# A second attention block moved to the first block's score scheme: stacked high and low parts, scores computed twice, maxima as contraction rows

**Profiler page.** How to read it: one execution, slowest core, us unless ns; L and a number is a source line. 1 busy time by engine, 2 the same in 40 slices (tenths; PEclk the granted TensorE clock), 3 DMA queues, 4 the chain that set the end, 5 groups by cost and what they waited for, 6 DMA issues and landing times.

```text
span 326.7 us, 7016 instructions; the slowest of 8 cores (323.1 to 326.7 us)
## 1 busy us (share of the span) xinstructions
PE 285.7 (87%) x2240; PEld 196.2 (60%) x2240; DVE 179.9 (55%) x512; ACT 184.4 (56%) x581; POOL 123.2 (38%) x318
## 2 busy tenths in 40 slices
PE   0187688899999999999899889999999999999995
PEld 0043344456555655566455578779777787777673
DVE  4413555466766666667664343332566656655773
ACT  8033345565666665566567521333877777777771
POOL 3563311354566555664553369003232033033000
PEclk9999879999999999999999979999999999999999
DMA  5804642455544333334430000000000000000000
GB/s 152 249 5 102 142 103 54 112 120 127 124 103 96 69 71 69 70 73 94 91 69 6 2 0 6 2 0 2 2 2 9 3 13 10 3 11 12 0 13 23
DMA packets 28005, 18.10 MB, mean 55 GB/s; under 512 B 2912, under 2 KB 26336, under 8 KB 27968
## 3 DMA queue, kind: packets, MB, share of 16 engines
q1 hardware_dynamic: 27968, 17.64, 23.7%
HBM read 6.16 MB, written 0.66 MB: 21 GB/s over the span
## 4 chain that ended last, share of the span: by engine, by line
PE 64%; POOL 10%; DVE 9%; issue 6%; DMA 5%; SPq 3%; ACT 1%; POOLq 0%; DVEq 0%; ACTq 0%
PE bank L1423 5%; PE bank L1420 5%; PE bank L719 5%; PE bank L1436 4%; PE bank L681 4%; PE bank L692 4%; PE bank L1022 3%; DVE negmax_a L562 3%; PE bank L1473 3%; DMA X<-in_x 3%; PE bank L708 3%; PE bank L656 3%; POOL h_a L231 2%; POOL xg_a L226 2%; PE bank L1395 2%
## 5 line engine op out<-in xcount | busy, mean ns | idle before, releaser
L562 DVE TENSOR_REDUCE negmax_a<-bank 128x4 f32<-128x512 f32 (+1 forms) x80 | 53.4, 670 | 27.8 <-PE bank L692 27.0
L495 ACT ACTIVATE pT_a<-bank 128x512 f32<-128x512 f32 (+1 forms) x80 | 47.8, 599 | 25.1 <-PE bank L708 25.1
L1208 ACT ACTIVATE p_l<-bank,negmax_l 128x116 f32<-128x116 f32 (+1 forms) x128 | 44.7, 355 | 7.7 <-DVE negmax_l L1274 6.4
L487 ACT ACTIVATE turned_a<-bank 128x512 fp32r<-128x512 f32 (+1 forms) x48 | 24.9, 529 | 40.3 <-PE bank L681 40.3
L1274 DVE TENSOR_REDUCE negmax_l<-bank 96x2 f32<-96x256 f32 (+1 forms) x64 | 26.2, 410 | 28.4 <-PE bank L1420 15.4
L692 PE MATMUL bank<-kB_a,turned_a 128*128 128x512 f32 x80 | 40.1, 508 | 0.9 <-DVE negmax_a L562 0.9
L719 PE MATMUL bank<-pT_a,vpad_a 128*32 128x128 f32 (+1 forms) x640 | 33.9, 285 | 0.0
L708 PE MATMUL bank<-qB_a,turned_a 128*128 128x512 f32 (+1 forms) x80 | 29.6, 402 | 0.9 <-DMA qB_a<-mT_a 0.9
L719 PEld LDWEIGHTS bank<-pT_a,vpad_a 128*32 128x32 f32 (+1 forms) x640 | 12.6, 108 | 21.0 <-issue 17.9
L1208 ACT ACTIVATION_READ_ACCUMULATOR p_l<-bank,negmax_l 128x1 f32 (+1 forms) x128 | 25.1, 196 | 0.0
L1155 POOL COPY xpad_l<-X 128x160 f32<-128x160 f32 x8 | 2.6, 322 | 53.2 <-PE bank L1473 53.2
(11 more groups left out here) (181 smaller groups left out, 663.1 us busy)
## 6 DMA issues: line engine op xcount, KB each, us to landing
kB_a<-turned_a SPq DMA_DIRECT2D x64, 80.0 KB, 2.2
qB_a<-turned_a SPq DMA_DIRECT2D x64, 80.0 KB, 2.2
last_pack_sb<-in_last_pack SPq DMA_DIRECT2D x4, 340.0 KB, 3.6
ff_pack_sb<-in_ff_pack SPq DMA_DIRECT2D x4, 320.0 KB, 3.2
VEC<-in_vectors SPq DMA_DIRECT2D x1, 640.0 KB, 11.2
out<-yt_l SPq DMA_DIRECT2D x8, 80.0 KB, 1.6
qB_a<-mT_a SPq DMA_DIRECT2D x32, 10.0 KB
self_pack_sb<-in_self_pack SPq DMA_DIRECT2D x1, 480.0 KB, 6.8
```

The source lines that it names most:

```text
L487: act.activation(blocks.turned[:, j % T_BUFS, a:b, :], bank[:, 0:128 * (b - a)].rearrange("p (g n) -> p g n", n=N), ACT.Copy).then_inc(tur ...
L495: act.activation(pT[0:keys(j), n % RING, :], T[n % 2][0:keys(j), :], ACT.Exp, scale=scale).then_inc(p_ready, 1)
L562: dve.tensor_reduce(negmax[:, j % 2, 4 * g:4 * g + 4], src, AX.X, ALU.max, negate=True).then_inc(s_reduced, 1)
L1208: last = act.activation(p[0:rows, u, c, at:at + cols], S[c % 2][0:rows, at:at + cols], ACT.Exp, bias=negmax[0:rows, m:m + 1], accum_out=su ...
```

**Starting point.**

| | before |
|---|---|
| median of 3 runs | 329.08 us (328.76 to 344.66) |
| the profiled execution, its own time | 328.42 us |
| its span on the slowest core (core 2) | 326.7 us |
| TensorE matmul busy | 285.7 us, 87% |
| ScalarE busy | 184.4 us, 56% |
| VectorE busy | 179.9 us, 55% |
| GpSimd busy | 123.2 us, 38% |
| chain that ended last, by engine | PE 64%, POOL 10%, DVE 9% |

**Computes.**

```python
enc, ca = context[:, :116], context[:, 116:]              # 116 keys; 4 tokens of 96 channels
hs = mha(x @ Wq, enc @ Wk, enc @ Wv)                       # main attention: 128 queries, 116 keys
ca_q1 = einsum('btc,th->bch', ca, Wq_ca)[:, indices, :]    # 96 distinct queries, spread to 128 rows
ca_hs1 = mha(ca_q1, x, x)                                  # branch: 96 queries, 128 keys
ca_hs2 = mha(ca_hs1 @ Wq, ca @ Wk_ca, ca @ Wv_ca)          # last branch: 4 keys
out = (hs + ca_hs2) @ Wout + b_out + x
```

**Change tried.** Scores are made from float32r (rounded) operands. Queries and keys are split into a high and a low part, stacked along the contraction (60 of 64 rows for a head, two heads to 128), and transposed on TensorE (turn_stack). Each score is computed twice: once with queries on the output partitions, for the maxima only, and once with keys there. For the second pass the negated maxima, split in two parts as well, are transposed, copied, and put by DMA into two contraction rows (maxima), so that the exponential on ScalarE needs no bias and its output is already in the layout that the product with the values wants. A column of ones in the padded values gives the sums; the numerators are copied, transposed, divided per head, and transposed back. The branch is done in the same way with block-masked operands (k1B, caB) that GpSimd makes. For the last branch, values times Wout are formed once ahead (tensor_values_out), so project_out adds the branch as a third matmul and weighted2 and add_branch go. Stages -4 to -2 of the old prologue become single steps placed between the first block's last feed-forward tiles.

The core of the diff follows; of the removed lines none are shown, they are the functions of the same names above, and "..." marks what is left out.

```diff
...
+        def maxima(j):
+            sp.wait_ge(mT_ready, j + 1)
+            sp.wait_ge(qB_loaded[j % 2], loads(j, 2 * 16))
+            for s in range(2):
+                to = qB[3 * DL + s:3 * DL + s + 1, j % 2, :, :, :].rearrange("p g r n -> p (g r) n").bitcast(F32)
+                sp.dma_start(to, mT[2 * HL * s:2 * HL * s + HL, j % 2, :]).then_inc(max_loaded[j % 2], 16)
+            sp.wait_ge(caB_ready, j + 1)
+            for s in range(2):
+                to = caB[CAK + s:CAK + s + 1, j % 2, :, :].bitcast(F32)
+                sp.dma_start(to, mT[2 * HL * s + HL:2 * HL * s + 2 * HL, j % 2, 0:C]).then_inc(max1_loaded[j % 2], 16)
...
+    def high_halves(act, j):
+        act.wait_ge(projected, j + 1)
+        if j >= 1:
+            act.wait_ge(turned, 3 * j)
+        act.activation(parted(ks, slice(0, 2)), headed(KV[:, 0:D]).broadcast_to([NE, HL, 2, DL]), ACT.Copy)\
+           .then_inc(high_ready, 1)
+        act.activation(parted(qs, slice(0, 3, 2)), headed(QK[:, 0:D]).broadcast_to([N, HL, 2, DL]), ACT.Copy)\
+           .then_inc(high_ready, 1)
+        act.activation(k1s[:, 0:64].rearrange("p (k n) -> p k n", k=2), QK[:, D:D + 32].unsqueeze(1).broadcast_to([N, 2, 32]),
+                       ACT.Copy).then_inc(high_ready, 1)
...
+        def exps(j, n):
...
+            rows, cols = (NE, 4 * N) if n < 2 else (N, 4 * C)
+            act.activation(pT[0:rows, f % RING, 0:cols], T[f % 2][0:rows, 0:cols], ACT.Exp, scale=scale).then_inc(p_ready, 1)
...
         def order(i, at):
+            at(exps, i, 0)
+            at(exp2, i - 1)
+            at(copy_turned_at, i + 2, K_PART)
+            at(exps, i, 1)
+            at(copy_turned_at, i + 2, Q_PART)
+            at(copy_p2T, i - 1)
+            at(exps, i, 2)
+            at(copy_turned_at, i + 2, K1_PART)
+            at(exps, i, 3)
+            at(copy_num, i)
+            at(copy_num1, i)
+            at(high_halves_at, i + 3)
+            at(copy_hsT, i)
+            at(copy_hs1T, i)
...
         def order(i, at):
+            at(reduce_max, i + 1, 0)
+            at(divide2, i - 1)
             if i == -1:
+                between(dve, 0)
+            at(reduce_max, i + 1, 1)
             at(reduce_max, i + 1, 2)
+            if i == -1:
+                between(dve, 1)
+            at(reduce_max, i + 1, 3)
+            at(copy_xT_at, i + 3)
+            at(result, i - 1)
+            at(copy_max, i + 1)
+            at(divide, i)
             at(divide1, i)
+            at(low_halves_at, i + 3)
             at(less_max2, i)
...
+    def project(pe, j):
+        pe.wait_ge(xT_ready, j + 1)
+        if j >= 2:
+            pe.wait_ge(mT_ready, j - 1)
+        pe.matmul(KV, M.ctxT[:, j, 0:NE], wkv, start=True, stop=True)
+        for t in range(2):
+            last = pe.matmul(QK, xT[:, N * t:N * t + N], wqa[t], start=(t == 0), stop=(t == 1))
+        last.then_inc(projected, 1)
...
+    def turn_stack(pe, j, part):
...
+        if part == K1_PART:
+            last = pe.transpose(TURN[0:CAR, 0:N], k1s[:, 0:CAR].bitcast(F32), M.ident[:, :])
+        else:
+            stack, n = ((ks, NE), (qs, N))[part]
+            for g in range(PAIRS):
+                src = stack[:, 2 * g:2 * g + 2, :].rearrange("p h c -> p (h c)").bitcast(F32)
+                last = pe.transpose(TURN[:, n * g:n * g + n], src, M.ident[0:n, 0:n])
+        last.then_inc(turned, 1)
...
+        def scores(j, n):
+            f = 4 * j + n
+            if f < 2:
+                pe.wait_ge(ffn.f_ready, 2 * FT - 1)
             else:
+                pe.wait_ge(s_reduced, f - 1)
             if n == 0:
+                pe.wait_ge(turned_copied, 3 * j + Q_PART + 1)
+                pe.wait_ge(kB_loaded[j % 2], loads(j, 2 * 16))
+            if n == 2:
+                pe.wait_ge(k1B_ready, j + 1)
+                pe.wait_ge(ca_ready, 1)
+            if n < 2:
+                for g in (2 * n, 2 * n + 1):
+                    last = pe.matmul(S[n % 2][:, 256 * (g % 2):256 * (g % 2) + 256], qd[:, j % 2, g, :],
+                                     kB[:, j % 2, g, :, :].rearrange("p r n -> p (r n)"), start=True, stop=True)
             else:
+                heads = slice(4 * (n - 2), 4 * (n - 2) + 4)
+                last = pe.matmul(S[n % 2][0:C, :], cad[:, j, :], k1B[:, heads, :].rearrange("p r n -> p (r n)"),
+                                 start=True, stop=True)
             last.then_inc(s_done, 1)
...
+        def turn_max(j):
+            pe.wait_ge(parts_ready, 2 * (j + 1))
...
+            pe.transpose(maxT_ps, parts[:, :, :].rearrange("p s n -> p (s n)").bitcast(F32), M.ident[:, :])\
+              .then_inc(max_turned, 1)
...
+        def scores_turned(j, n):
+            f = 4 * j + n
+            if f < 2:
+                pe.wait_ge(ffn.f_ready, 2 * FT)
+            else:
+                pe.wait_ge(p_ready, f - 1)
+            if n == 0:
+                pe.wait_ge(max_loaded[j % 2], loads(j, 2 * 16))
+            if n == 2:
+                pe.wait_ge(max1_loaded[j % 2], loads(j, 2 * 16))
+            if n < 2:
+                for g in (2 * n, 2 * n + 1):
+                    last = pe.matmul(T[f % 2][0:NE, 256 * (g % 2):256 * (g % 2) + 256], kd[:, j % K_BUFS, g, :],
+                                     qB[:, j % 2, g, :, :].rearrange("p r n -> p (r n)"), start=True, stop=True)
+            else:
+                heads = slice(4 * (n - 2), 4 * (n - 2) + 4)
+                last = pe.matmul(T[f % 2][:, 0:4 * C], k1d[:, j % K_BUFS, :],
+                                 caB[:, j % 2, heads, :].rearrange("p r n -> p (r n)"), start=True, stop=True)
+            last.then_inc(t_done, 1)
...
+        def turn_num(j):
+            pe.wait_ge(num_copied, j + 1)
+            for t in range(2):
+                last = pe.transpose(numT_ps[:, 128 * t:128 * t + 128], numS[:, N * t:N * t + N], M.ident[:, :])
+            last.then_inc(num_turned, 1)
...
+        def turn_hs(j):
+            pe.wait_ge(hs_ready, j + 1)
+            for t in range(2):
+                last = pe.transpose(hsT_ps[:, N * t:N * t + N], hs[:, LA * t:LA * t + LA], M.ident[:, :])
+            last.then_inc(hs_turned, 1)
...
+        def turn_p2(j):
+            pe.wait_ge(p2_ready, j + 1)
+            pe.wait_ge(low_ready, 3 * min(j + 4, B))
+            pe.wait_ge(v_copied, min(j + 4, B))
+            pe.wait_ge(mT_ready, min(j + 2, B))
+            pe.matmul(PRJ[p2_rows(j), 0:N], p2[:, 2, :], E[:, :], start=True, stop=True).then_inc(p2_turned, 1)
+        def project_out(j):
+            mine = p2_rows(j)
+            pe.wait_ge(hsT_ready, j + 1)
+            pe.wait_ge(max2_ready, 2 * (j + 1))
+            pe.wait_ge(p2T_ready, j + 1)
+            for t in range(2):
+                pe.matmul(PV1[:, 0:D], hsT[:, N * t:N * t + N], wout[:, t, :], start=(t == 0), stop=False)
+            pe.matmul(PV1[:, 0:D], p2T[mine, :], fold.v2w[mine, j // 4, :], start=False, stop=True,
+                      tile_position=(mine.start, 0)).then_inc(out_done, 1)
...
         def order(i, at):
+            at(scores, i + 1, 0)
             if i == -1:
+                between(pe, 0)
+            at(scores_turned, i, 0)
+            at(scores, i + 1, 1)
+            at(turn_stack_at, i + 2, K_PART)
+            at(scores_turned, i, 1)
+            if i == -1:
+                between(pe, 1)
+            at(scores, i + 1, 2)
             at(turn_p2, i - 1)
+            at(turn_stack_at, i + 2, Q_PART)
             at(weighted, i, 0)
+            at(scores_turned, i, 2)
+            if i == -1:
+                between(pe, 2)
             at(scores, i + 1, 3)
             at(project_out, i - 1)
+            at(weighted, i, 1)
+            at(scores_turned, i, 3)
+            at(turn_stack_at, i + 2, K1_PART)
+            at(turn_x_at, i + 3)
+            at(weighted, i, 2)
+            at(turn_num, i)
+            at(weighted, i, 3)
+            at(turn_max, i + 1)
+            at(turn_num1, i)
+            at(project_at, i + 3)
+            at(turn_hs, i)
+            at(turn_hs1, i)
             at(scores2, i)
         stages(order, first_stage, last_stage)
     P = Programs()
...
```

More of the change, by code:

```diff
@@ L29 @@
 NE = NC_ - CA
-LA, LB = 100, 60
+LA, LB = 80, 80
 J = 2 * B
 NORM_STEPS = 4
-LAST_ON_VECTOR = (0, 2)
 LOOKAHEAD = 4
@@ L827, in tensor_values @@
         pe.wait_ge(attn.x_ready, J)
[L828 to L831, removed]
+        for t in range(2):
+            last = pe.matmul(VALUES[0:LA, 256 * t:256 * t + 256], W.piece("wvca", C)[:, LA * t:LA * t + LA],
+                             ca32[:, :, :, :].rearrange("p b n t -> p (b n t)"), start=True, stop=True)
         last.then_inc(v2_done, 1)
@@ L836, in vector_values, with tensor_values_out, scalar_values_out @@
         dve.wait_ge(v2_done, 1)
-        dve.tensor_tensor(v2[:, :, :], VALUES[:, :].rearrange("p (g n) -> p g n", g=B // 4),
-                          W.piece("vmask").unsqueeze(1).broadcast_to([128, B // 4, 256]), ALU.mult).then_inc(v2_ready, 1)
```

(261 more changed lines are left out.)

593 lines of the change are left out of this document (287 added, 306 removed).

**Predicted.** TensorE bound the old second block; now a stage's handoff chain was to set about 12.1 to 12.5 us, near the old 12.17. Last stages save some 9 us, the start loses 6 to 8: almost no change, likeliest 327.5 us, range 316 to 339.

**Outcome.** Slower: a run takes 6.6% more time than it did.

The changed kernel takes 353.86 us (median of five, 348.61 to 361.6) against 329.12 us before: slower, by a ratio of 1.0664 with a 95% interval of 1.0562 to 1.0766. The ratio is formed from undisturbed executions of both, so it is a little smaller than that of the two medians. The profiled execution took 353.86 us, its span is 351.8 us on the slowest core.

What follows compares the result with a forecast made beforehand.

Steps and rivals of the forecast that it cites:

- TensorE drops to 8 to 8.5 us of work, but I do not expect the gain: Second block, per element: TensorE work estimated at 8 to 8.5 us; the 3.5 to 4 us times eight not expected.
- About 12.1 to 12.5 us for a full stage: Second block: durations and handoffs within one stage add to about 12.1 to 12.5 us, near the old 12.17.
- the sum of durations and handoffs: Second block, full stage: small softmax, numerators, projection, halves, branch copy and scores with handoffs, about 12.1 to 12.5 us.
- all those durations: Second block: operation times added for a full stage, such as 2.2 us small softmax, 1.2 us projection, 1.4 us halves.
- The last three stages save some 9 us: End of the second block: the last three stages, without projections and stacks, save some 9 us.
- The start loses about 6 to 8 us: Second block's start: about 6 to 8 us lost to the first maxima's DMA round trip and the old kernel's earlier scores.
- The way to slower that was named, each handoff 0.1 us dearer: Second block: each handoff costs 0.1 us more, stage 13 us, time 336 us; slower in any way had chance 0.22.

**Why the prediction was wrong.**

**The main cause.** The kernel became slower because TensorE now waits in every stage of the second block and its granted clock falls from 2.4 to 1.2 GHz there for long stretches. With extra, useless matmuls put into those waits and nothing else changed, the mean clock of the eight cores, 0.885 to 0.913, came to 0.984 to 0.990, as high as in the kernel before, and the time went from 353.86 to 335.47 us; by the ratios, 4.6 of the 6.6% that the change cost. It is probably a lower bound, since the extra matmuls made a full stage 0.1 us longer themselves (12.63 instead of 12.52 us).

**"TensorE drops to 8 to 8.5 us of work, but I do not expect the gain": right in kind, about 1 us too low.** In one stage at full clock TensorE was busy for 9.74 of 12.53 us by its records, and most of the rest was waiting; before, it was busy for all of the 12.17 us.

**"About 12.1 to 12.5 us for a full stage": right at full clock.** Measured 12.52 us on a core whose clock stood at 1.00, against 12.17 us in the kernel before. So the sum of durations and handoffs held in its total; its parts were not measured one by one.

**The step that failed: all those durations were taken at full clock.** They came from stretches in which TensorE hardly paused, and by the forecast's own numbers (8 to 8.5 of 12.1 to 12.5 us) it would now wait for some 30% of each stage. That its clock could fall with such waiting was left out, and so were full stages of 13.6 to 14.3 us, of which every core shows some. The rows suggest that the loop partly mends itself, which would be why the clock swings: at 1.2 GHz TensorE becomes the slow engine and its waits shrink (8.79 of 10 us busy at 0.50), and on one core it was busy for all of the 4 us before the clock returned at about 254 us. Waiting did not bring the clock down everywhere, though: on that core four waits a stage, 2.7 us together, left it at 1.00 from 260 to 310 us. It fell there at about 234 us, after 4 us in which TensorE was busy for 1.93 us, and again at about 312 us, after 6 us with 4.25 us busy, in the first of the emptier last stages. The Trainium skill, "TensorE: Matmul & The Clock Gate", section "Part 1: The HAM clock gate", says that the half clock is the default and that activity releases it. The trace agrees: from 240 to 250 us one core had 0.50 in the changed kernel and 1.00 once the waits were filled. The same page's section "A second HAM failure mode: psum-queue depth-cycling" tells of a kernel whose clock swings because TensorE idles briefly but often between groups of matmuls. The trace agrees here too: on the same core no wait of TensorE from 225 to 340 us was longer than 1.4 us, and the clock went between 0.50 and 1.00.

**"The last three stages save some 9 us": the second step that failed, with the clock and without it.** They have the least TensorE work, and the clock stood at 0.50 to 0.60 there. With the waits filled in the first five stages only, the part from the sixth element on took 43.5 us on one core; with the last ones filled too, 36.7 us. But even at a clock of 1.00 the stages saved nothing against the old kernel. The scores of the last branch are the same step in both kernels (L1480 before, L1649 in the kernel with the waits filled); those of the fifth and of the eighth element, on core 2:

```profile
288.45 0.45 PE L1480 MATMUL bank<-wk_k,hs_l 128*96 128x32 f32 x4
...
319.51 0.45 PE L1480 MATMUL bank<-wk_k,hs_l 128*96 128x32 f32 x4
```

```profile
295.76 0.53 PE L1649 MATMUL bank<-wk_k,hs1T_l 80*96 80x32 f32 x4
...
326.80 0.53 PE L1649 MATMUL bank<-wk_k,hs1T_l 80*96 80x32 f32 x4
```

The last three stages took 31.06 us before and 31.04 us with the waits filled (where the extra matmuls may have lengthened them a little). The forecast set the shorter stages against full ones; three full stages of the old kernel are 36.5 us, but its last three had been short already.

**"The start loses about 6 to 8 us": about right.** With the waits filled, the first element's scores of the last branch came at 243.2 us on the mean of the eight cores, against 237.8 us before: 5.4 us later.

**The way to slower that was named, each handoff 0.1 us dearer, was not the one.** With TensorE's order relaxed so that the small branch holds up less, a stage at full clock fell from 12.52 to 12.04 us, but the clock still fell (0.863 to 0.930 by core), and the time, 355.78 us and scattered from 344.49 to 361.84 us, shows no clear gain.

**What stays open.** Some 2% remain with the clock held (335.47 against 329.43 us). On the mean of the eight cores the start accounts for 5.4 us of it and the four full stages behind it, of some 12.6 instead of 12.17 us, for 1.7 us; the last three stages are equal and the end is 0.9 us shorter. Which of TensorE's waits alone brings the clock down was not tried, nor why the same waits did so on some cores and not on others.

**What to carry to other kernels.**

Taking work from the engine that sets the pace pays only as far as the chain behind it gets shorter; where it does not, TensorE begins to wait, its clock can fall to half, and the work that is left costs more (the same four matmuls 1.49 instead of 0.81 us here). When a forecast says that TensorE will wait for part of a loop, sum that loop at both clock levels before trusting it, and give the last, emptier stages the low one. A quick test on a slow result is to fill the waits with matmuls that nobody reads: if the clock rises and the time falls, the clock was the loss, not the dependencies.

**What was not expected of the hardware.**

Where TensorE's longest wait was 1.4 us, but several came in every stage, the granted clock fell to 0.50 and stayed there for 10 us and more; in the kernel before, its longest wait in the same part was 0.7 us on the same core, and the clock stood at 1.00. Where it falls differs from core to core in one execution, with the same instructions: on one core it was 1.00 from 260 to 310 us, on another 0.50 from 235 to 255 us and 0.61 from 275 to 285 us. The time of this one program lay between 348.61 and 361.6 us in five runs, and with the waits filled between 335.04 and 337.07 us in four; how much of that scatter comes from the clock was not separated.
